# A gated attention and feed-forward block on one core: batch 0's x and y turned by TensorE, W1 products in token halves, ctx of two batches quantised by GpSimd, weights turned by DMA, one order for all batches

**Profiler page.** The page is one execution under the profiler, slowest core; times in us unless marked ns, Lnnn a source line. Parts: engine busy times, 40 slices in busy tenths (PEclk is TensorE's granted clock), DMA queues, the critical chain, the costliest instruction groups (busy, mean ns, idle before and its releaser), DMA issues.

```text
span 254.2 us, 2411 instructions
## 1 busy us (share of the span) xinstructions
PE 187.0 (74%) x842; PEld 91.7 (36%) x842; DVE 157.2 (62%) x295; ACT 106.8 (42%) x140; POOL 38.9 (15%) x39
## 2 busy tenths in 40 slices
PE   0910053688099996917999962999999699998694
PEld 0300051134034752402447521444663244483241
DVE  3699997779886769471936877296387431007222
ACT  2633965964299320597121079902119201303000
POOL 2159691011000250100000620000010000000000
PEclk9999995679659998895999996799999799999689
DMA  6999940130800124077240009924102962001712
GB/s 229 386 388 387 335 96 0 21 62 4 165 0 0 35 50 84 0 141 190 83 83 3 0 0 167 207 83 103 21 3 39 208 167 83 3 0 25 141 65 100
DMA packets 54155, 26.39 MB, mean 104 GB/s; under 512 B 46971, under 2 KB 46975, under 8 KB 54143
## 3 DMA queue, kind: packets, MB, share of 16 engines
q1 hardware_dynamic: 54136, 26.24, 39.7%
q10 hardware_dynamic: 8, 0.01, 0.0%
HBM read 11.56 MB, written 4.19 MB: 62 GB/s over the span
## 4 chain that ended last, share of the span: by engine, by line
issue 34%; PE 26%; DVE 18%; DMA 13%; ACT 4%; POOL 3%; SPq 1%; POOLq 0%; DVEq 0%; ACTq 0%
DMA cx<-in_ctx 6%; PE bank L898 4%; PE bank L911 4%; DVE bn L509 3%; DMA zT<-zhl 3%; PE bank L912 3%; PE bank L913 3%; PE bank L888 3%; PE bank L889 3%; PE bank L890 3%; DVE amax L531 3%; POOL x L314 2%; DMA yT<-yhl 2%; DVE x L607 2%; PE bank L871 2%
## 5 line engine op out<-in xcount | busy, mean ns | idle before, releaser
L898 PE MATMUL bank<-VT_hi,yT 128*128 128x512 f16 x128 | 41.8, 389 | 2.1 <-DVE x L607 2.1
L911 PE MATMUL bank<-UT_hi,zT 128*128 128x512 f16 x64 | 28.1, 440 | 20.0 <-DMA zT<-zhl 20.0
L396 ACT ACTIVATE hT<-bank,b,wdown 128x512 f32<-128x512 f32 x16 | 12.4, 776 | 46.8 <-PE bank L890 46.8
L660 DVE SCALAR_TENSOR_TENSOR x<-bank,undo_o,x 128x512 f32<-128x512 f32 x16 | 12.0, 750 | 30.4 <-PE bank L913 30.4
L888 PE MATMUL bank<-yT,W_hi 128*128 128x512 f16 x64 | 25.5, 398 | 7.1 <-DMA yT<-yhl 7.1
L912 PE MATMUL bank<-UT_lo,zT 128*128 128x512 f16 x64 | 28.0, 437 | 0.0
L306 POOL TENSOR_TENSOR root<-ve,minus_half 128x4 f32<-128x4 f32 (+1 forms) x9 | 8.9, 993 | 122.0 <-DVE ve L516 122.0
L913 PE MATMUL bank<-UT_hi,zT 128*128 128x512 f16 x64 | 27.3, 427 | 0.0
L889 PE MATMUL bank<-yT,W_hi 128*128 128x512 f16 x64 | 25.4, 397 | 0.0
L890 PE MATMUL bank<-yT,W_lo 128*128 128x512 f16 x64 | 25.3, 395 | 0.0
L898 PE MATMUL bank<-VT_lo,yT 128*128 128x512 f16 x64 | 25.0, 390 | 0.0
(11 more groups left out here) (107 smaller groups left out, 291.5 us busy)
## 6 DMA issues: line engine op xcount, KB each, us to landing
x<-in_x SPq DMA_DIRECT2D x8, 512.0 KB, 10.6
cx<-in_ctx SPq DMA_DIRECT2D x4, 1024.0 KB, 13.1
out<-x SPq DMA_DIRECT2D x16, 256.0 KB, 2.0
hT<-in_L_ffn_W SPq DMA_DIRECT2D x1, 1024.0 KB, 12.8
yT<-in_L_ffn_V SPq DMA_DIRECT2D x1, 1024.0 KB, 14.4
zT<-in_L_ffn_U SPq DMA_DIRECT2D x4, 256.0 KB, 8.8
xqT<-xq SPq DMA_TRANSPOSE x10, 3.2
yT<-yhl SPq DMA_TRANSPOSE x8, 4.7
```

What stands on the lines that cost most here:

```text
L898: last = mm(v_bank[t][:, :], s[:, c, :], m[:, c, :], start=(n == 0), stop=(n == 3 * C - 1))
L911: mm(o_bank[t][:, :], hi[:, e, :], UT_hi[:, e, :], start=(e == 0), stop=False)
```

**Starting point.**

| | before |
| --- | --- |
| median of 3 runs | 253.88 us (253.63 to 255.84) |
| profiled execution | 255.98 us |
| its span | 254.2 us |
| TensorE busy | 187.0 us (74%) |
| VectorE busy | 157.2 us (62%) |
| ScalarE busy | 106.8 us (42%) |
| GpSimd busy | 38.9 us (15%) |
| mean granted TensorE clock | 0.898 |

**Task.**

```python
def _L0_xattn_ref(input, weight, bias):
    x_dq = _fp8_quant_dequant(input)
    w_dq = _fp8_quant_dequant(weight)
    out = jnp.einsum('bmk,bkn->bmn', x_dq, w_dq)
    out = out + bias
    return out
...
def _L0_ffn_ref(x, U, V, W1, b1, W2, b2):
    h = jax.nn.relu(jnp.einsum('bsd,de->bse', x, W1) + b1)
    alpha = jax.nn.softmax(jnp.einsum('bse,ek->bsk', h, W2) + b2, axis=-1)
    vx = jnp.einsum('krd,bsd->bskr', V, x)
    uvx = jnp.einsum('kdr,bskr->bskd', U, vx)
    out = jnp.einsum('bsk,bskd->bsd', alpha, uvx)
    return out
x = x + jnp.tanh(g_xattn[0]) * _L0_xattn_ref(_layernorm(x, axis=-1), ctx_2048, mask_Bx1xS2_ff0)
x = x + jnp.tanh(g_ffn[0]) * _L0_ffn_ref(_layernorm(x, axis=-1), L0_ffn_U, L0_ffn_V, L0_ffn_W1, L0_ffn_b1, L0_ffn_W2, L0_ffn_b2)
return x
```

**Patch.** Loads: ctx of all batches comes before x of batches 1 to 3. Batch 0: the normed x and y are transposed by TensorE into PSUM; ScalarE and VectorE scale, round and split there and write the turned xq and y straight to SBUF; no DMA transposes them. The W1 products of batch 0 are made for two token tiles at a time. GpSimd quantises ctx of batches 0 and 1 (it did batch 0) and also scales W1 and makes its lo part. V and U are split as they were loaded and turned by DMA transposes of hi and lo. z is turned tile by tile (it was pairs), all four tiles ahead of the next y. Batch 0 takes the order of the other batches on TensorE and VectorE behind its W1 products. The program is longer than this core of the diff; in the later parts the removed lines are left out.

```diff
             load_x(0)
-            load_ctx(0)
-            load_x(1)
-            load_ctx(1)
-            load_ctx(2)
-            load_ctx(3)
-            load_x(2)
-            load_x(3)
+            for b in range(B):
+                load_ctx(b)
+            for b in range(1, B):
+                load_x(b)
...
+            def turn_z(b, t):
+                sp.wait_ge(z_hi_ready, T * b + t + 1)
+                sp.wait_ge(z_lo_ready, T * b + t + 1)
+                sp.dma_start_transpose(zT[:, t], zhl[:, t].rearrange("p h q -> p (h q)")).then_inc(z_turned[t], 16)
+            def turn_weight(dst, src, ready, turned):
+                sp.wait_ge(ready, 2)
+                for i in range(2):
+                    sp.dma_start_transpose(dst[:, 2 * i:2 * i + 2].rearrange("p g c s -> p (g c) s"),
+                                           src[:, 2 * i:2 * i + 2].rearrange("p g n -> p (g n)")).then_inc(turned, 16)
...
-            for t in range(T):
-                sp.wait_ge(xq_ready, t + 1)
-                sp.dma_start_transpose(xqT[:, t], xq[:, t * D:(t + 1) * D]).then_inc(xq0_turned[t], 16)
-            turn_y_pair(0, 0)
-            turn_y_pair(0, 1)
+            turn_weight(VT_hi, V_hi, v_hi_ready, v_hi_turned)
+            sp.wait_ge(attn_ready, T)
+            turn_xq_pair(1, 0)
+            turn_weight(VT_lo, V_lo, v_lo_ready, v_lo_turned)
+            turn_xq_pair(1, 1)
+            turn_weight(UT_hi, U_hi, u_hi_ready, u_hi_turned)
+            turn_weight(UT_lo, U_lo, u_lo_ready, u_lo_turned)
             for b in range(B):
                 ahead = b + 1 < B
-                if ahead:
+                if b and ahead:
                     sp.wait_ge(attn_ready, T * (b + 1))
                     turn_xq_pair(b + 1, 0)
                     turn_xq_pair(b + 1, 1)
                 if b:
                     sp.wait_ge(o_ready, T * b)
-                else:
-                    sp.wait_ge(u_turned, E)
-                turn_z_pair(b, 0)
+                for t in range(T):
+                    turn_z(b, t)
...
                     turn_y_pair(b + 1, 0)
-                turn_z_pair(b, 1)
-                if ahead:
                     turn_y_pair(b + 1, 1)
...
             inverse_root(0, 0, T)
+            add_mask(0, 0, T)
             inverse_root(1, T, 2 * T)
-            add_mask(0, 0, T)
+            pool.wait_ge(mask_spread, B)
+            shift_ctx(0, 0)
+            shift_ctx(0, 1)
+            unshift_ctx(0, 0)
+            inverse_root(2, 2 * T, 3 * T)
+            unshift_ctx(0, 1)
+            pool.wait_ge(wscale_ready[0], 1)
+            nc.gpsimd.tensor_scalar(W1_raw[:, :, :], W1_raw[:, :, :], wup[:, 0:1], 1.0, ALU.mult, ALU.mult)\
+              .then_inc(w1_scaled, 1)
+            inverse_root(3, 3 * T, 4 * T)
+            pool.wait_ge(w1_scaled, 1)
+            pool.wait_ge(w1_hi_ready, 1)
+            for c in range(C):
+                nc.gpsimd.tensor_tensor(W1_lo[:, c, :], W1_raw[:, c, :], W1_hi[:, c, :], ALU.subtract)\
+                  .then_inc(w1_lo_ready, 1)
             add_mask(1, 0, T)
-            inverse_root(2, 2 * T, 3 * T)
-            pool.wait_ge(mask_spread, B)
-            shift_ctx(0)
-            inverse_root(3, 3 * T, 4 * T)
-            shift_ctx(1)
-            unshift_ctx(0)
-            unshift_ctx(1)
+            shift_ctx(1, 0)
+            shift_ctx(1, 1)
             inverse_root(4, 0, 2)
+            unshift_ctx(1, 0)
             inverse_root(5, 2, T)
-
-            pool.wait_ge(vy_ready, 1)
+            unshift_ctx(1, 1)
+            inverse_root(6, T, 2 * T)
+            pool.wait_ge(vy_ready, T)
             add_mask(2, 0, T)
...
+            def scale_x0(t):
+                act.wait_ge(xn0_turned, t + 1)
+                nc.scalar.activation(magic[:, 0, t * D:(t + 1) * D], xn0_bank[t][:, :], ACT.Abs, scale=qscale20[:, 0:1])
+                nc.scalar.activation(xn0_bank[t][:, :], xn0_bank[t][:, :], ACT.Copy, scale=qscale[:, 0:1])\
+                  .then_inc(x_scaled, 1)
+            def split_weight(src, dst, n, ready):
+                act.wait_ge(wscale_ready[n], 1)
+                act.wait_ge(w_summed, n + 1)
+                for i in range(2):
+                    nc.scalar.activation(dst[:, 2 * i:2 * i + 2], src[:, 2 * i:2 * i + 2], ACT.Copy,
+                                         scale=wup[:, n:n + 1]).then_inc(ready, 1)
...
+            def hi_y0(t):
+                act.wait_ge(y0_turned, t + 1)
+                nc.scalar.activation(yT[:, 0, t, 0:C, :].rearrange("p c s -> p (c s)"), y0_bank[t][:, :], ACT.Copy)\
+                  .then_inc(y_hi_ready, 1)
...
             scale_half(1, 0, 0)
             scale_half(1, 0, 1)
+            norm_x(1, 1)
+            sum_abs(0, W1_raw[:, :, :], W1_hi)
             norm_x(2, 2)
+            act.wait_ge(w1_scaled, 1)
+            nc.scalar.activation(W1_hi[:, :, :], W1_raw[:, :, :], ACT.Copy).then_inc(w1_hi_ready, 1)
             norm_x(3, 3)
...
+            scale_half(1, 1, 0)
+            scale_half(1, 1, 1)
+            act.wait_ge(b1_turned, 1)
+            nc.scalar.activation(b1[:, :], b1_at, ACT.Copy).then_inc(b1_ready, 1)
             act.wait_ge(qscale_ready[0], 2)
             for t in range(T):
...
+                scale_x0(t)
+            act.wait_ge(mask_added, 2 * T)
+            sum_abs(1, V_raw, V_hi)
+            scale_half(0, 1, 0)
+            split_weight(V_raw, V_hi, 1, v_hi_ready)
             act.wait_ge(ln_ready, 5)
...
+            whole_y(0, 0)
+            whole_y(0, 1)
+            hi_y0(0)
+            hi_y0(1)
             act.wait_ge(ln_ready, 6)
...
+            whole_y(0, 2)
+            whole_y(0, 3)
+            hi_y0(2)
+            hi_y0(3)
+            scale_half(0, 1, 1)
+            sum_abs(2, U_raw, U_hi)
             act.wait_ge(b1_ready, 1)
...
+            def lo_y0(t):
+                dve.wait_ge(y_hi_ready, t + 1)
+                v.tensor_tensor(yT[:, 0, t, C:2 * C, :].rearrange("p c s -> p (c s)"), y0_bank[t][:, :],
+                                yT[:, 0, t, 0:C, :].rearrange("p c s -> p (c s)"), ALU.subtract).then_inc(y_lo_ready, 1)
...
+            floor_ctx(0, 0)
+            floor_ctx(0, 1)
             half_stats(2, 0)
...
             half_stats(2, 1)
             spread_stats(2 * T, 3 * T, mv_of_x)
             half_stats(3, 0)
             norms(2, 2 * T, 3 * T, mv_of_x, newt_of_x)
...
             half_stats(3, 1)
             spread_stats(3 * T, 4 * T, mv_of_x)
...
+            weight_scale(0)
+            x_max(1)
             norms(3, 3 * T, 4 * T, mv_of_x, newt_of_x)
...
             x_max(2)
             x_max(3)
             all_max(0)
...
+            floor_ctx(1, 0)
             scales(0)
+            floor_ctx(1, 1)
             for t in range(T):
...
+                shift_x0(t)
                 if t:
                     join(1)
...
+                    unshift_x0(t - 1)
...
+            weight_scale(1)
             norms(5, 2, T)
...
+            lo_y0(0)
+            lo_y0(1)
+            shift_x(1, 0)
+            unshift_x(1, 0)
+            lo_y0(2)
+            lo_y0(3)
+            weight_lo(1, V_raw, V_hi, V_lo, v_hi_ready, v_lo_ready)
+            shift_x(1, 1)
+            unshift_x(1, 1)
+            weight_scale(2)
             link(v.scalar_tensor_tensor(undo_o[:, :], wdown[:, 1:2], 1.0 / Z_DOWN, wdown[:, 2:3], ALU.mult, ALU.mult))
             join()
             link(v.tensor_tensor(undo_o[:, :], undo_o[:, :], tgates[:, 1:2], ALU.mult))
...
+            weight_lo(2, U_raw, U_hi, U_lo, u_hi_ready, u_lo_ready)
...
+            def turn_xn0(t):
+                for c in range(C):
+                    at = t * D + c * P
+                    last = transpose(xn0_bank[t][:, c * P:(c + 1) * P], xn[:, 0, at:at + P], ident[:, :])
+                last.then_inc(xn0_turned, 1)
+            def turn_y0(t):
+                pe.wait_ge(y_ready, t + 1)
+                for c in range(C):
+                    at = t * D + c * P
+                    last = transpose(y0_bank[t][:, c * P:(c + 1) * P], xn[:, 0, at:at + P], ident[:, :])
+                last.then_inc(y0_turned, 1)
...
+            for t in range(T):
+                pe.wait_ge(xq_ready, t + 1)
+                if t < 2:
+                    pe.wait_ge(qscale_ready[t], 2)
+                elif t == 2:
+                    pe.wait_ge(b1_ready, 1)
                 for c in range(C):
...
+                    attn_product(0, t, c)
+            spread_sum(1)
+            keep_warm(12, bank[2])
+            pe.wait_ge(x1_ready, 2)
+            turn_y0(0)
+            turn_y0(1)
+            keep_warm(6, bank[2])
+            pe.wait_ge(y_lo_ready, 2)
+            pe.wait_ge(w1_lo_ready, C)
+            pe.wait_ge(wscale_ready[1], 1)
+            hidden(0, 0, 0, 2)
             pe.wait_ge(x1_ready, T)
...
+            turn_y0(2)
+            turn_y0(3)
             for e in range(1, C):
...
+                hidden(0, e, 0, 2)
+            pe.wait_ge(y_lo_ready, T)
```

(233 more changed lines are left out.)

300 lines of the change are left out of this document (77 added, 223 removed).

**Estimate beforehand.** Up to about 70 us a serial chain for batch 0 was taken to bound the kernel, then TensorE with its waits for turned z; 253.9 + 5 - 6 - 6 - 3.5 = 243.4 us, range 236 to 251 us.

**After the run.** Change in run time: -6.6%.

The changed kernel takes 238.8 us (median of 4 runs, 235.72 to 239.37); the kernel before took 254.59 us beside it (253.63 to 255.84). The ratio is 0.9337, with a 95% interval of 0.9231 to 0.9442: 15.8 us or 6.6% faster.

What follows compares the result with a forecast made beforehand.

Steps and rivals of the forecast that it cites:

- The scale of x comes 5 us later: Start of batch 0: the last maximum of x waits for GpSimd's fourth inverse root, behind W1 multiply and ctx passes; plus 5 us.
- The turning by TensorE takes 6 us off the start, so the first W1 product starts where it did: Start of batch 0: xq and y transfers leave the chain, W1's cast and W1_lo the critical engines; together minus 6 us.
- In batch 0 most of the 7.0 us wait for z goes, -6 us: U products of batch 0: z turned tile by tile, all ahead of y, removes most of the wait; minus 6 us.
- Batches 1 to 3 save 1 to 2 us each, partly given back: -3.5 us: Batches 1 to 3: one z tile, available earlier, replaces a pair; y turned after z gives part back; minus 3.5 us.
- The way to the other side: Batch 0: root chain costs 9 us, queued weight transfers delay V products and first z by 6 us or more; near 258 us.

**Why the total was right, and which steps of it missed.**

The forecast was 243.4 us (236 to 251), the measured time 238.8 us. The main cause of the 15.8 us is that z is turned in single tiles and ahead of the next y: with that alone, put into the old kernel, it took 238.3 us, and with that alone, and VectorE's order that goes with it, taken out of the new kernel it took 251.7 us. The rewrite of batch 0, most of the diff, adds nothing that can be measured on top.

- **The scale of x comes 5 us later.** Right in its size: it was ready at 48.3 us instead of 43.1 us. The reason named, the fourth inverse root of GpSimd, was the smaller part: VectorE sat idle 0.9 us for it, but 3.0 us for the third, and 0.8 us for the last norm, which ScalarE did behind the W1 cast.
- **The turning by TensorE takes 6 us off the start, so the first W1 product starts where it did.** This missed. From the scale of x to the first W1 product it took 27.3 us before and 24.7 us after: 2.7 us less, not 6. Up to the first attention product 4.0 us were saved, but from there to the first W1 product it took 1.3 us longer (20.8 us instead of 19.4 us). Four things stand against the forecast:
  - The two transfers (2.49 and 4.63 us) did leave the chain, but what replaces them, counted at about 2 us for x and y together, took 4.3 us for y alone, from its first transpose on TensorE (68.69 us) to the first W1 product (72.98 us). The last 1.0 us of that are filler matmuls (`keep_warm`), which ran on when the second lo part of y was ready.
  - W1's cast, which was to leave the critical engines, stayed on ScalarE, ahead of the last norm of x (1.91 us).
  - ScalarE split V, and waited for V's scale, before it made the first y, which no term counted; with the split behind the first two tiles of y the kernel took 233.8 us.
  - GpSimd's new ctx work blocked three small VectorE operations for 3.7 us together, also not counted; with two of its four passes put behind the second norm the two larger stalls went, and the kernel took 237.3 us, not told apart from 238.8 us.

  So the first W1 product came 2.6 us later than before. At the end of the V products the kernel after was 2.2 us ahead (101.54 us against 103.73 us), but then it waited 1.9 us for the first z, so that the start came out at zero, where -1 us had been counted.
- **In batch 0 most of the 7.0 us wait for z goes, -6 us.** The mechanism was right: the wait went whole, and from the first U product to the first W1 product of batch 1 it took 19.8 us before and 12.4 us after, 7.4 us less. That this is so near to the wait is in part luck: the matmuls of the stage also ran at a granted clock of 1.00 instead of 0.83, and against that a wait of 1.4 us for y came in ahead of the W1 products. With both pairs merely put ahead of y in the old kernel, the stretch from the V products to there shrank as much as with tiles (to 13.4 us each).
- **Batches 1 to 3 save 1 to 2 us each, partly given back: -3.5 us.** The mechanism was right and the size wrong: they gave 10.1 us. The waits for the first z fell from 6.9, 2.8 and 3.3 us to 3.7, 0 and 1.9 us, which is 7.4 us: a tile's transfer is 1.0 to 1.3 us shorter, and since it waits for the lo part of one tile and not of two it starts earlier, counted from the end of the V products by 1.9 us in batches 1 and 2 and by 0.5 us in batch 3. The clock, not counted at all, gave 3.8 us: from their first to their last matmul the three U stages took 38.3 us before and 34.5 us after, with granted clocks of 0.83, 0.86 and 0.78 before and 0.78, 1.00 and 1.00 after (in the one profiled execution of each). The size of this part is not firm: with both pairs ahead of y in the old kernel the waits of these batches stayed, and its three stages took 34.8 us in the profiled execution, the fastest of four. Turning y after z cost at most 1.0 us before the W1 products of batch 3 and none in batch 2.
- **The way to the other side** (a root chain of 9 us, weight transfers holding up V and z in batch 0) did not happen: the scale came 5.2 us later, and TensorE's waits show none for a turned weight.

So the time came out inside the range although the sizes missed: the gain up to the first W1 product was counted 3.6 us too high, of which 0.9 us was left at the first U product, and the gain of batch 0 was counted 1.4 us and that of the last three batches 6.6 us too low (as between the two profiled executions). The forecast was right that the gain lies in turning z, and too small for it.

**What to carry to other kernels.**

Turn what the next product needs in the smallest piece that product can start on, and queue nothing ahead of it that is needed later; here a dozen lines on a transfer queue were worth all that the whole diff brought. When a transfer is taken out of a chain, look at each in-order engine for what now stands just ahead of the chain's next step: here one weight split on ScalarE cost 3.6 us at the first W1 product and 5.0 us in the median time. A shortened TensorE wait may pay twice, once for itself and once in the clock of the matmuls behind it: in the five profiled kernels with z by tiles the U stages of batches 2 and 3, behind waits of 0 to 1.9 us, took 10.5 us each at a granted clock of 1.00; in the three with z in pairs, behind waits of 2.7 to 3.5 us, five of the six took 11.9 to 13.4 us and one 10.5 us.

**What the runs showed of the hardware that was not expected.**

Small VectorE operations waited for whole GpSimd operations. Timeline rows of the kernel after, VectorE and then GpSimd:

```profile
51.45 0.68 DVE L619 SCALAR_TENSOR_TENSOR xqT<-magic,bank 128x512 f16<-128x512 bf16 x1
...
55.04 0.61 DVE L747 SCALAR_TENSOR_TENSOR undo_a<-aall 128x1 f32<-128x1 f32 x1
...
60.52 1.60 DVE L541 SCALAR_TENSOR_TENSOR newt_of_x<-mv_of_x,root 128x2 f32<-128x2 f32 x1
62.16 0.16 DVE L543 SCALAR_TENSOR_TENSOR newt_of_x<-newt_of_x,root 128x2 f32<-128x2 f32 x1
...
65.53 1.97 DVE L541 SCALAR_TENSOR_TENSOR newt_of_x<-mv_of_x,root 128x2 f32<-128x2 f32 x1
```

```profile
51.39 4.24 POOL L321 TENSOR_TENSOR cx<-magic,cx 128x1024 f32<-128x1024 bf16 x2
...
59.98 2.14 POOL L327 TENSOR_TENSOR cq<-magic,cx 128x1024 f16<-128x1024 bf16 x1
...
65.36 2.14 POOL L327 TENSOR_TENSOR cq<-magic,cx 128x1024 f16<-128x1024 bf16 x1
```

60.52 + 1.60 = 62.12 = 59.98 + 2.14, and 65.53 + 1.97 = 67.50 = 65.36 + 2.14: each VectorE operation ended when the GpSimd operation did, where the next ones took 0.16 us. Their two inputs lie in SBUF. The one at 55.04 us ended at 55.65 us, as the GpSimd work begun at 51.39 us did (55.63 us). The operation at 51.45 us, one of whose inputs is in PSUM, took its usual 0.68 us beside a GpSimd operation. The Trainium skill, "SBUF — State Buffer", section "Who interferes with whom", says that a VectorE instruction with two SBUF inputs contends with a GpSimd instruction that reads SBUF, and that the order of issue decides which of them blocks; the trace agrees: the VectorE operations started 0.54 and 0.17 us behind the GpSimd ones and took 1.60 and 1.97 us.

The same stall stands ahead of z in batch 1, in both kernels. In the kernel after, VectorE and then GpSimd:

```profile
135.33 1.22 DVE L541 SCALAR_TENSOR_TENSOR newt_of_x<-mv_of_x,root 128x4 f32<-128x4 f32 x1 [0.58 <-POOL root L307]
136.59 1.19 DVE L543 SCALAR_TENSOR_TENSOR newt_of_x<-newt_of_x,root 128x4 f32<-128x4 f32 x1
137.81 1.19 DVE L545 SCALAR_TENSOR_TENSOR rstd<-newt_of_x,root 128x4 f32<-128x4 f32 x1
139.03 1.19 DVE L547 SCALAR_TENSOR_TENSOR nmr<-mv_of_x,rstd 128x4 f32<-128x4 f32 x1
```

```profile
135.27 4.93 POOL L315 TENSOR_TENSOR x<-x,late_mask 128x512 f32<-128x512 f32 x4
```

The same four operations took 0.16 us each in the stage of batch 0; here they took 4.8 us together, while GpSimd added the mask of batch 3, and the operations that make z stand behind them on VectorE. They are on the chain that ended last, ahead of the z transfer of 143.10 us, for which TensorE waited 3.7 us. No run moved that mask work, so what it would give is not measured.

The granted clock hung on TensorE's gaps, but not on their length alone: in the kernel after, the U stage ran at 1.00 after a wait of 1.9 us and at 0.78 after 3.7 us; after 2.8 us it ran at 0.86 in the kernel before, and after 2.7 us at 1.00 with both pairs ahead of y in that kernel. In the slow part matmuls of 512 columns start 0.43 us apart, in the fast part 0.22 us. The Trainium skill, "TensorE: Matmul & The Clock Gate", "Part 1: The HAM clock gate", has two clock levels, 1.2 and 2.4 GHz, of which activity releases the upper; the two spacings agree with it.
